# When the input and output weights of the next expert, and the first x tiles, are requested

## What was changed

The order of the x tiles' work at the start, their buffers (eight instead of four), the index table of input chunk 3, and the order of GpSimd's requests in a block are changed. Waits for the stored projection tiles are moved to the two requests that need them.

```diff
 def build_order():
-    o = [..., ("LS", 2), ("LS", 3), ("NW", 2, 2)]
+    o = [..., ("LS", 2), ("LS", 3), ("NW", 2, 2),
+         ("LS", 4), ("LS", 5), ("XT", 0), ("LN", 2)]
     for t in range(8):
-        if t in (2, 4):
-            o += [("LS", t + 2), ("LS", t + 3), ("NW", t + 2, 2)]
-        o.append(("XT", t))
-        if t + 2 < 8:
-            o.append(("LN", t + 2))
+        if t + 1 < 8:
+            o.append(("XT", t + 1))
+        if t + 3 < 8:
+            o.append(("LN", t + 3))
         o.append(("V", t, 0))
+        if t == 0:
+            o += [("LS", 6), ("LS", 7), ("NW", 4, 4)]
...
-    xs = [sb(f"xs{i}", [128, D], F32, XSO[i]) for i in range(4)]
+    XSO += [OTH + 27 * KB + 512, OTH + 31 * KB + 512, 120 * KB, 124 * KB]
+    xs = [sb(f"xs{i}", [128, D], F32, XSO[i]) for i in range(8)]
...
     def sp_program(q):
...
+        for ti in range(4, 8):
+            load_x(ti)
         for it in ORDER:
             if n == "LN":
                 q.wait_ge(s_ln, ti + 1)
-                if ti < 4:
-                    load_x(ti + 4)
...
     def pool_program(g):
-        g.wait_ge(d_x[1], 16)
+        g.wait_ge(d_x[0], 16)
         g.dma_start(out=wv[0][:], ...)
-        g.wait_ge(d_x[3], 16)
+        g.wait_ge(d_x[5], 16)
         g.dma_start(out=wv[1][:], ...)
-        g.wait_ge(d_x[3], 32)
+        g.wait_ge(d_x[7], 16)
         for p in range(NP):
             g.dma_start(out=wqk[p][:], ...)
...
         def scatter(b):
             g.wait_ge(s_ye, b + 1)
             if b:
                 g.wait_ge(d_sc, 16 * b)
+            else:
+                for i in range(4):
+                    g.wait_ge(d_o[i], 16 * (6 if i < 2 else 2))
...
         g.wait_ge(s_ao, 64)
-        for i in range(4):
-            g.wait_ge(d_o[i], 16 * (6 if i < 2 else 2))
         for b in range(NB):
-            if b:
-                g.wait_ge(s_y, 4 * b - 3)
-                rows(sbp[0][:], wb_in[0], idx_s, b - 1, d_b[0])
...
             if b:
                 scatter(b - 1)
-            if b + 1 < NB:
-                g.wait_ge(s_h0, 4 * b + 4)
-                for q in range(2):
-                    rows(wad[q][2], wa_in[3], idx_d[0][q], b, d_a[3])
             if b:
                 g.wait_ge(s_y, 4 * b)
                 rows(sbp[3][:], wb_in[3], idx_s, b - 1, d_b[3])
+            if b + 1 < NB:
+                g.wait_ge(s_h0, 4 * b + 4)
+                g.wait_ge(s_y, 4 * b + 1)
+                rows(sbp[0][:], wb_in[0], idx_s, b, d_b[0])
+                if b == 0:
+                    for i in (2, 3):
+                        g.wait_ge(d_o[i], 16 * 2)
+                for q in range(2):
+                    rows(wad[q][2], wa_in[3], idx_d[1][q], b, d_a[3])
```

More of the change, by code:

```diff
@@ L42, in build_order @@
 def build_order():
-    o = [("LS", 0), ("LS", 1), ("NW", 0, 2), ("LN", 0), ("LN", 1), ("LS", 2), ("LS", 3), ("NW", 2, 2)]
+    o = [("LS", 0), ("LS", 1), ("NW", 0, 2), ("LN", 0), ("LN", 1), ("LS", 2), ("LS", 3), ("NW", 2, 2),
+         ("LS", 4), ("LS", 5), ("XT", 0), ("LN", 2)]
     for t in range(8):
-        if t in (2, 4):
-            o += [("LS", t + 2), ("LS", t + 3), ("NW", t + 2, 2)]
-        o.append(("XT", t))
-        if t + 2 < 8:
-            o.append(("LN", t + 2))
+        if t + 1 < 8:
+            o.append(("XT", t + 1))
+        if t + 3 < 8:
+            o.append(("LN", t + 3))
         o.append(("V", t, 0))
+        if t == 0:
+            o += [("LS", 6), ("LS", 7), ("NW", 4, 4)]
     o.append(("GS",))
@@ L277, in build_program @@
     d_bvb = sem("d_bvb")
-    d_x = [sem(f"d_x{i}") for i in range(4)]
+    d_x = [sem(f"d_x{i}") for i in range(8)]
     d_xne = sem("d_xne")
@@ L347, in ocount, with xslot, xcount @@
         return sum(1 for i in range(t + 1) if oslot(i) == oslot(t))
+    def xslot(t):
+        return t if t < 8 else t % 4
+    def xcount(t):
+        return 1 if t < 8 else t // 4
     def xnrow(t):
@@ L630, in dve_program @@
                 ti = it[1]
-                v.wait_ge(d_x[ti % 4], 16 * (ti // 4 + 1))
+                v.wait_ge(d_x[xslot(ti)], 16 * xcount(ti))
                 for h in range(2):
-                    v.bn_stats(st6[:, h * 6:(h + 1) * 6], xs[ti % 4][:, h * 512:(h + 1) * 512])
+                    v.bn_stats(st6[:, h * 6:(h + 1) * 6], xs[xslot(ti)][:, h * 512:(h + 1) * 512])
                 v.drain()
@@ L944, in act_program @@
                 ti = it[1]
-                s.wait_ge(s_st, ti // 2 * 2 + 2 if ti < 8 else ti // 4 * 4 + 4)
+                s.wait_ge(s_st, 2 if ti < 2 else 4 if ti < 4 else ti // 4 * 4 + 4)
                 if ti >= 10:
@@ L948, in act_program @@
                     s.wait_ge(d_xn[ti % 2], 16 * ((ti - 8) // 2))
-                s.activation(out=xnrow(ti)[:], in_=xs[ti % 4][:], func=AF.Identity, bias=nb_[:, ti:ti + 1],
+                s.activation(out=xnrow(ti)[:], in_=xs[xslot(ti)][:], func=AF.Identity, bias=nb_[:, ti:ti + 1],
                              scale=rs[:, ti:ti + 1]).then_inc(s_ln, 1)
@@ L1027, in load_x @@
         def load_x(ti):
-            q.dma_start(out=xs[ti % 4][:], in_=x_in[ti * 128:(ti + 1) * 128, :]).then_inc(d_x[ti % 4], 16)
+            q.dma_start(out=xs[xslot(ti)][:], in_=x_in[ti * 128:(ti + 1) * 128, :]).then_inc(d_x[xslot(ti)], 16)
         def load_xT(j):
```

## The computation

```python
xn = _layernorm(x, axis=-1)                      # x: (8, 2048, 1024)
x = x + attn(xn) + ffn(xn)
# attn: 16 heads of 64, windows of 256 queries that see 512 keys
qkv = xn @ w_qkv.T + b_qkv
out = softmax(q @ k.T * SCALE) @ v @ w_proj.T + b_proj
# ffn: 8 experts, the best 2 of each token, hidden size 2048
top_v, top_i = jax.lax.top_k(xn @ gate_w.T + gate_b, 2)
act = (xt @ w0[e].T + b0[e]) * silu(xt @ w1[e].T + b1[e])
out_e = act @ w2[e].T + b2[e]
out = sum over the 2 experts of softmax(top_v) * out_e
```

## The kernel as it stood

| what | value |
|---|---|
| median of 3 runs | 1465.88 us (1449.4 to 1483.92) |
| the profiled execution: its time | 1449.57 us |
| its span (core 3, the slowest) | 1447.7 us |
| spans of the other cores | 1407.4 to 1446.1 us |
| TensorE busy | 1282.0 us, 89% |
| GpSimd's DMA queue, share of 16 engines | 59.3%, 139.96 MB |
| chain that ended last: TensorE / DMA | 59% / 17% |

### One profiled run, no edit

The page is one execution under the profiler, slowest core; times in us unless marked ns, Lnnn a source line. Parts: engine busy times, 40 slices in busy tenths (PEclk is TensorE's granted clock), DMA queues, the critical chain, the costliest instruction groups (busy, mean ns, idle before and its releaser), DMA issues.

```text
span 1447.7 us, 27206 instructions; the slowest of 8 cores (1407.4 to 1447.7 us)
## 1 busy us (share of the span) xinstructions
PE 1282.0 (89%) x7514; PEld 617.4 (43%) x7514; DVE 863.2 (60%) x3549; ACT 454.1 (31%) x624; POOL 538.3 (37%) x520
## 2 busy tenths in 40 slices
PE   3698889999778989979998989997998997999995
PEld 1343444444344334434443444443443443444442
DVE  4325567886378565646654655664665664666672
ACT  2213334544455132222322322231322232233232
POOL 0100000000100254545564654664564664566551
PEclk9899999999989999999999999999999999999998
DMA  8824701111579688995899995899897699962222
GB/s 222 170 94 146 203 2 67 66 45 45 120 192 189 141 147 151 152 174 82 134 161 164 151 162 90 134 164 165 150 165 119 116 166 157 146 111 32 36 31 30
DMA packets 82634, 180.69 MB, mean 125 GB/s; under 512 B 55799, under 2 KB 55927, under 8 KB 72896
## 3 DMA queue, kind: packets, MB, share of 16 engines
q0 software_dynamic: 71696, 139.96, 59.3%
q1 hardware_dynamic: 10800, 38.98, 8.0%
HBM read 1513.05 MB, written 33.03 MB: 1068 GB/s over the span
## 4 chain that ended last, share of the span: by engine, by line
PE 59%; DMA 17%; DVE 7%; issue 5%; POOL 3%; ACT 3%; another core or an unknown queue 2%; DVEq 2%; SPq 0%; ACTq 0%; POOLq 0%
PE ps L552 23%; PE psav L530 13%; DMA sb<-wb,idx_s 12%; PE psg L394 6%; PE psg L378 4%; PE psg L446 4%; DMA wex<-wa,idx_s 2%; POOL wex L1104 2%; PE ps L472 2%; PE psav L495 1%; DMA ob<-x 1%; PE psg L539 1%; DVE brow L913 1%; PE psav L500 1%
## 5 line engine op out<-in xcount | busy, mean ns | idle before, releaser
L552 PE MATMUL ps<-wex,xTb 128*128 (+1 forms) x2496 | 570.2, 382 | 16.5 <-DMA wex<-wa,idx_d 12.9
L552 PEld LDWEIGHTS ps<-wex,xTb 128*128 128x128 bf16 x2496 | 245.9, 99 | 319.4 <-issue 33.2
L530 PE MATMUL psav<-sb,acT 128*128 128x512 bf16 x1248 | 306.9, 390 | 53.5 <-DMA sb<-wb,idx_s 45.3
L926 DVE TENSOR_TENSOR t<-ps,brow 128x512 f32<-128x512 f32 x156 | 107.9, 692 | 324.0 <-PE ps L552 228.2
L1104 POOL DMA_INDIRECT wex<-wa,idx_d x228 | 233.4, 1024 | 141.9 <-PE ps L552 48.9
L1013 ACT ACTIVATE sil<-t 128x512 bf16<-128x512 f32 x156 | 98.5, 631 | 553.2 <-DVE t L926 505.5
L913 DVE STREAM_SHUFFLE brow<-cb 128x128 f32<-128x128 f32 x1248 | 271.6, 294 | 0.1
L1104 POOL DMA_INDIRECT sb<-wb,idx_s x152 | 150.9, 993 | 116.6 <-remote 54.9
L530 PEld LDWEIGHTS psav<-sb,acT 128*128 128x128 bf16 x1248 | 117.1, 100 | 174.4 <-issue 69.1
L977 ACT ACTIVATE exp<-ps,c_shift 128x1024 bf16<-128x1024 f32 (+1 forms) x128 | 128.7, 1058 | 122.2 <-PE ps L472 116.8
L937 DVE TENSOR_TENSOR act<-t,sil 128x512 bf16<-128x512 f32 x156 | 108.3, 695 | 38.8 <-issue 37.8
(11 more groups left out here) (159 smaller groups left out, 835.8 us busy)
## 6 DMA issues: line engine op xcount, KB each, us to landing
xs<-x SPq DMA_DIRECT2D x16, 512.0 KB, 6.5
xTc<-xTc SPq DMA_DIRECT2D x8, 1024.0 KB, 7.3
ob<-x SPq DMA_DIRECT2D x16, 512.0 KB, 5.2
out<-ob SPq DMA_DIRECT2D x16, 512.0 KB, 3.9
wex<-wa POOLq DMA_DIRECT2D x4, 2048.0 KB
xn_scratch<-xnr SPq DMA_DIRECT2D x16, 256.0 KB, 7.3
wqk<-wqk POOLq DMA_DIRECT2D x8, 512.0 KB, 18.9
sb<-wb POOLq DMA_DIRECT2D x4, 1024.0 KB
```

Of the source, the lines that this page charges most:

```text
L530: m = t.matmul(psav[h][:], acT[s % 2][:, j * 128:(j + 1) * 128], rhs, start=nn == 0 and j == 0, stop=nn == 3 and j == 3)
L552: m = t.matmul(dst, xTb[b % 2][:, k * 128:(k + 1) * 128], rhs, start=k == 0, stop=k == 7)
L926: v.tensor_tensor(t1[s % 2][:], ph1[s % 2], brow[s % 2][0][:], ALU.add).then_inc(s_t1, 1)
```

## Forecast, written ahead of the run

In the expert blocks input weights and transfer engines were taken to bind, at some 165 GB/s. The terms +10 +25 -13 -3 gave +19 us, shaded to +12: 1478 us, range 1435 to 1505.

## Timing with the edit

Run time went up by 1.5%.

The changed kernel takes 1472.11 us (median of 20 runs); the kernel before, run beside it, 1459.19 us. The ratio of the two is 1.0146, 95% interval 1.0108 to 1.0185: it is slower by about 21 us.

The account below looks back on a forecast made before the run.

Parts of the forecast that it names:

- two opposed stages: Expert blocks: +10 us for chunk 3 and +25 for chunk 0; start: 13 us go.
- The waits behind input chunk 3 go: Expert blocks: output-chunk waits behind input chunk 3, about 6 us for each of seven experts, go.
- A wait of about 8 us per expert in their place; +1.5 us for each: Expert blocks: chunk 3, requested 6 us after chunk 2, is late; +1.5 us for each of seven experts, +10 summed.
- Chunk 0 would land 8 us late in four-block experts; +25 us: Four-block experts: chunk 0 follows directly behind chunk 3; four such experts, +32 us less some overlap, say +25.
- 13 us go at the start: Start: statistics of x tiles 4 to 7 stop binding TensorE's wait for transposed tiles; 13 us go.
- Waiting later for the stored tiles saves 3 us: First expert block: waiting later for the stored projection tiles saves 3 us.
- The sum: Whole kernel: +10 +25 -13 -3 = +19 us, shaded to +12 on the median.
- The shading: Whole kernel: +19 us lowered to +12 on the median, since the slowest core may not be the same.
- The other way that was thought possible: Expert waits: 40 us go, only 20 return; with the start, 1430 us; faster by over 2% had chance 0.20.

## Afterwards

### Why the prediction was right, and which terms were off

An expert's input weights come in four chunks of 2 MB, its output weights in four of 1 MB, and they are requested while the expert before it runs, which takes four or five blocks. The forecast was slightly slower, 1478 us in 1435 to 1505, with two opposed stages: the experts lose and the start gains. That is what happened: 1472.11 us, 1.46% slower.

**The main cause.** Requesting input chunk 3 of the next expert in the third block of the running one, 9 us after chunk 2 and 2.5 us before chunk 0, is what makes the kernel slower. With chunk 3 put back into the second block and everything else as changed, the kernel took 0.9862 of the time before, against 1.0146 with it in the third; moved to the third block alone, in the kernel before, it cost 1.0288; and with the new order of requests and the old start it is the step from 0.991 to 1.0263. Three pairs: 2.9, 2.9 and 3.6%, each uncertain by a little over 1%.

That it is the bytes shows in the changed kernel with chunk 3's loads made empty and its requests kept: the waits for input chunks fell from 83.7 to 22.9 us on core 3. In the changed kernel the transfer engines' busy share is 0.44 and 0.59 in the 20 us in which the second block used to fill them (0.94 and 1.10 before), and about 1.0 in the 30 us after, in the last 20 of which TensorE is busy half the time. The change does not add a byte; it moves 2 MB out of a stretch that then stands half empty into one that has no room left.

**"The waits behind input chunk 3 go."** The forecast was that TensorE's waits for output chunks vanish once their empty requests stand ahead of input chunk 3. Right: TensorE waited for output chunks 45.3 us before and 0.7 after. An empty request completes only when the full one ahead of it has landed: 20.37 us for 0 bytes. The Trainium skill, in "DMA: Bandwidth & Descriptors", section "Queues, rings and completion order", says of requests that SyncE and ScalarE issue that the semaphore increment at a request's end lands only after every earlier write from the same DMA engine. Here GpSimd issues them, and the trace shows the same, with those 20.37 us. The new order of requests alone brought the kernel before to 0.991.

**"A wait of about 8 us per expert in their place; +1.5 us for each."** The forecast was that chunk 3, asked for just behind chunk 2, is late at its own step. Right: the wait for chunk 3 at step 3 of the fourth block is 9.02, 5.84, 9.50, 8.40, 9.60, 7.18 and 6.57 us, 8.0 on average, where the seven waits behind it before had 6.0. The term should have been 8 less 6, that is +2 for each of seven and +14 in all, where +10 was counted. Two readings under it were off: chunk 3 follows chunk 2 by 9 us and not 6, since the two output requests and a wait for TensorE now stand between them, and the two chunks took 33 us from chunk 2's request in the expert shown and not 29 to 31.

**"Chunk 0 would land 8 us late in four-block experts; +25 us."** Right mechanism, and two sizes wrong that in part cancelled, which was luck. In the kernel before, chunk 0 landed 17.89 us after its request and was waited for only 0.29 us, so 8 us late would be some 26 us after the request. It took 32 to 34 us, that is 15 to 16 us late. But chunk 3's wait falls between chunk 0's request and its due time: in the expert shown, 9.5 us of that wait and 2.1 us of slower products behind it hid all of the lateness but 4.45 us. The four waits for chunk 0 in four-block experts are 2.06, 4.45, 4.54 and 6.69 us, 18 in all and not 25, and all waits for chunk 0 rose by 18, from 3.5 to 21.3 us. The kernel with chunk 2 requested in the second block and chunk 3 in the third showed it from the other side: with chunk 3's wait at 4 us or less, chunk 0, though it landed sooner, was waited for 28.1 us.

**"13 us go at the start."** Nearly right: 14 us at the first score product on core 3 (106.8 to 92.6), 10 us by the experts' first product on the median core, 6 on core 3. There, some was given back at about 390 us: the attention stage waits for a residual tile whose load runs beside the first expert's weights, and that wait grew from 8.3 to 14.5 us. In whole time, two pairs of kernels that differ by the start alone put it at 0.5% (0.991 to 0.986) and 1.1% (1.0263 to 1.0146); the intervals overlap in both, so its worth in whole time is not settled.

**"Waiting later for the stored tiles saves 3 us."** Wrong, but small: TensorE's first wait for chunk 0 was 2.78 us before and is 3.20 after. GpSimd did issue that (empty) request earlier, 4.4 us after the experts' first product instead of 12.5. But output chunks 1 and 2 stand ahead of it in the queue, requested 0.7 to 0.8 us after that product in both kernels, and TensorE's wait ended 18.7 us after their request before and 19.1 us after it now. That it is their landing that counts is read from this order, not tried.

**The sum.** +19 us was counted and then shaded to +12, since another core might be the slowest. The ratio says +21. The shading was the wrong way round: all cores lost in the expert stage, the median core 46 us, so none was there to take over with less.

That the sum came near is in part luck. Its two terms for the expert stage, +10 and +25, stand against a rise of the waits from 61.7 to 84.4 us on core 3, the core it was counted on, that is by 23, and by 34 on the median core. Slower products were left out of it. On core 5, whose expert stage took 50 us more, the waits counted here took 32 us more, the products with expert weights 10 us more (874.0 to 884.0 us), and short gaps in front of them most of the rest. On core 3 the stage took only 18 us more: 23 us of waits and 4 us of slower products (877.1 to 881.2), less 8 us of other gaps that the kernel before had.

The other way that was thought possible, that 40 us of waits go and only 20 return and the kernel takes 1430 us, did not come: 45 went and 67 came. It is what the kernel with chunk 3 back in the second block does: there 43 us went and 26 came on core 3, and its median is 1425.06 us.

### What to carry to other kernels

A move of a load costs nothing only if the stretch it goes to has room: write down per block what is asked for and when it is due, and check both the moved load and what is requested right behind it. Where several loads share one queue and each is waited for, empty ones too, put those that are due first, and empty, ahead of the large one: that was worth 0.9% here (0.3 to 1.6%). When a change has two parts, time each part; here a gain of 1.4% lay inside a loss of 1.5%.

### What the runs showed of the hardware

A wait of TensorE is dearer than its length. After a wait of 9.50 us for input chunk 3 on core 3 of the changed kernel, 16 products took 5.71 us, where 16 take 3.61 at full clock; the granted clock from 783 to 793 us was 0.56, that is nearly all of it at 1.2 GHz and not 2.4. After each of the ten longest waits for weights on that core, 4.45 to 9.60 us, 16 products took 5.03 to 6.53 us. In the kernel before, the long waits lay ahead of the products with output chunks, and eight of those took 3.29 us instead of 1.89:

```profile
771.43 3.29 PE L530 MATMUL psav<-sb,acT 128*128 128x512 bf16 x8 [7.02 <-DMA sb<-wb,idx_s]
```

So the slow products changed sides with the waits: on core 3 the mean of a product with input weights went from 382 to 390 ns and that with output weights from 390 to 379.

That wait of 7.02 us was for an empty request, which had landed 20.37 us after its issue. An empty request costs GpSimd as much as a full one, too: of the two requests for chunk 3 from 763.47 us on in the changed kernel one is empty, and both took 0.99 us.
